# Attention probabilities turned in 32x32 squares on VectorE and placed by DMA, in place of transposes on TensorE

## The chip, the cores and the metric

One core of one Trainium2 chip runs the whole program in one launch. The metric is the device time of that execution in microseconds; the time of a kernel is the median of several runs. One further execution of each kernel is taken with the hardware profiler, and all rows below come from that one.

## The reference

Three blocks in sequence on `x` of 128 sequences x 64 tokens x 160 channels, all in float32. The change touches only the attention of the second and third.

```python
# block 1: cross attention to ctx (128, 64, 256), 20 heads of 8; not touched by the change
def _attention(x, ctx, wq, wk, wv, wo, bo):       # 20 heads of 64
    q, k, v = heads(x @ wq), heads(ctx @ wk), heads(ctx @ wv)
    sim = einsum('bhid,bhjd->bhij', q, k) * 64 ** -0.5
    attn = softmax(sim, axis=-1)
    return merge(einsum('bhij,bhjd->bhid', attn, v)) @ wo + bo
n = layer_norm(x, ln1); x = x + _attention(n, n, a1...)            # self
n = layer_norm(x, ln2); x = x + _attention(n, context, a2...)      # cross
x = geglu_ff(layer_norm(x, ln3)) + x
```

## The kernel before

The 8192 tokens are worked in 16 groups of 512 tokens, eight sequences each. `ip_attention` does block 1, `attention` does the self stage and then the cross stage (32 groups in one run of loops), `feed_forward` the rest. Each engine has its own instruction stream, written out by hand; semaphores count what is done and waits compare with constants or with the loop's group number. There is no planner: what an engine does next is the order of its own `body`.

In `attention`, one group has ten slots s = 0 to 9. In each slot TensorE projects one 128-column piece of the queries, one of the keys and one of the values (each a chain of float32r matmuls: a rounded high part, a low part and a remainder), and ScalarE copies each from its PSUM bank to SBUF. Two slots make a unit, called x or w: four heads of eight sequences, five units a group (`QUADS`). The softmax of a unit, `QuadSoftmax`, runs behind the projections over three more units:

- slot 2(w+1): `score` (64 matmuls of 64x64, two PSUM banks, one copy of them only), then on VectorE `maximum` and `shift` (scores minus maximum, into `e[w % 3]`), then on ScalarE `exponential`, in place.
- slot 2(w+1)+1: on VectorE `add_up` and `invert`, on GpSimd `normalise`, in place.
- slots 2(w+2) and 2(w+2)+1: `transpose` on TensorE, four 128x128 transposes in each of the two, into the one bank `turned`; behind each, `copy` on ScalarE into `probT`.
- slot 2(w+3): `times_values` (64 matmuls of 64x64) reads `probT`; ScalarE's `output` copies the result to `outs`, and `project_out` takes it with `wo` in slots 5 to 7 of the next group.

So a unit of one group ends in the next; slots 0 to 4 hold the ends of the group before. Around that, VectorE also does the layer norm of the next group (`statistics`, `normalise`) and the residual additions (`add`), GpSimd the affine part and the residual's bias, and SP's queue the loads and stores of the tokens: per group one load of the next tile (`ln.load`), one of the context in the cross stage (`load_ctx`), one store and one load of the residual (`load_again`).

PSUM has eight banks: two for scores, two for the product's output, one `turned`, one `y`, and two `proj`, which the three projections share in turn: in slot s queries and values use bank s % 2, keys the other one, and each waits for ScalarE's copy of the one before it in the same bank. In the even slots TensorE's order is queries, (output projection,) scores, values product, keys, transposes, values.

## Time and profile before

| | |
|---|---|
| median of 3 runs | 2759.62 us (2755.65 to 2760.92) |
| the profiled execution | 2757.03 us, span 2755.2 us |
| TensorE matmul busy | 2670.6 us (97%), 39168 instructions |
| VectorE busy | 1415.6 us (51%) |
| ScalarE busy | 1479.5 us (54%) |
| GpSimd busy | 824.2 us (30%) |
| DMA moved | 97.97 MB in 132911 packets |
| mean granted clock of TensorE | 0.990 |

The span runs from the first to the last instruction, and some 1.8 us lie outside it. Busy times of matmuls overlap, since they are pipelined, so a busy share is not the price of an instruction: that is the distance from its start to the start of what follows. Idle time of an engine counts only where the engine is the one that others wait for.

### The profile page before, as it was taken

The page shows a single profiled execution, that of the slowest core. Times are in us where ns is not written, and L with a number is a line of the kernel's source. Part 1 is how long each engine was busy: PE and PEld are TensorE (multiplying, and loading weights), DVE is VectorE, ACT ScalarE, POOL GpSimd, SP SyncE. Part 2 cuts the span into 40 slices and gives each one's busy share as a digit, 9 for nine tenths or more (in the row PEclk, how much of TensorE's full clock was granted, in tenths as well). Part 3 has the DMA queues.
Part 4 walks back from the last instruction along what each step waited for, and adds up shares of the span by engine and source line. Part 5 has one row for each costly group of instructions (what it writes and reads, how often), then busy time and mean ns, then how long its engine had stood idle before and what let it go on. Part 6 is the DMA issues. An engine that isn't in the chain of part 4 may idle for free. (4 is left out here: it accounts for less than half of the span.)

```text
span 2755.2 us, 91619 instructions
## 1 busy us (share of the span) xinstructions
PE 2670.6 (97%) x39168; PEld 2248.2 (82%) x39168; DVE 1415.6 (51%) x2289; ACT 1479.5 (54%) x2638; POOL 824.2 (30%) x584
## 2 busy tenths in 40 slices
PE   7989999899999999999999999999999999989999
PEld 5767777678888888888888888888888888877887
DVE  6997877554444444444545434444444344425554
ACT  6666666556556655666555555555555555532222
POOL 3434434323223232322222222222222222223343
PEclk9999999999999999999999999999999999999999
DMA  2222121210000000100111010000100000002211
GB/s 72 70 68 68 46 68 39 70 40 17 16 19 28 16 16 16 30 16 16 30 42 49 24 33 24 28 24 24 31 24 24 24 24 24 16 12 62 59 58 53
DMA packets 132911, 97.97 MB, mean 36 GB/s; under 512 B 5088, under 2 KB 132576, under 8 KB 132576
## 3 DMA queue, kind: packets, MB, share of 16 engines
q1 hardware_dynamic: 123936, 82.97, 10.3%
q10 hardware_dynamic: 8640, 9.70, 1.2%
q8 instruction: 311, 5.10, 0.7%
q14 instruction: 24, 0.20, 0.0%
HBM read 71.69 MB, written 20.97 MB: 34 GB/s over the span
## 5 line engine op out<-in xcount | busy, mean ns | idle before, releaser
L275 POOL TENSOR_TENSOR att_sm_e<-att_sm_e,att_sm_inverse 128x1024 f32<-128x1024 f32 x160 | 304.8, 1905 | 1437.8 <-DVE att_sm_inverse L258 1437.8
L251 DVE TENSOR_REDUCE att_sm_total<-att_sm_e 128x16 f32<-128x1024 f32 x160 | 195.0, 1219 | 391.1 <-ACT att_sm_e L262 391.0
L795 PE MATMUL att_sm_y<-att_wo,att_outs 128*128 128x160 f32 x2560 | 370.7, 300 | 5.2 <-DVE ln_xo L466 4.4
L795 PEld LDWEIGHTS att_sm_y<-att_wo,att_outs 128*128 128x128 f32 x2560 | 359.8, 191 | 15.0 <-issue 6.3
L631 ACT ACTIVATE att_outs<-att_sm_out 128x512 f32<-128x512 f32 x320 | 177.4, 596 | 340.2 <-PE att_sm_out L783 291.1
L234 DVE TENSOR_REDUCE att_sm_top<-att_sm_scores 128x16 f32<-128x1024 f32 x160 | 195.6, 1223 | 294.8 <-PE att_sm_scores L764 294.2
L618 ACT ACTIVATE att_values<-att_sm_proj 128x512 f32<-128x512 f32 x320 | 191.6, 599 | 253.9 <-PE att_sm_proj L749 253.9
L610 ACT ACTIVATE att_keys<-att_sm_proj 128x512 f32<-128x512 f32 x320 | 191.3, 598 | 176.0 <-PE att_sm_proj L733 175.3
L603 ACT ACTIVATE att_queries<-att_sm_proj 128x512 f32<-128x512 f32 x320 | 189.7, 593 | 93.2 <-PE att_sm_proj L715 93.2
L241 DVE TENSOR_TENSOR att_sm_e<-att_sm_scores,att_sm_top 128x1024 f32<-128x1024 f32 x160 | 195.9, 1224 | 19.4
L764 PEld LDWEIGHTS att_sm_scores<-att_keys,att_queries 64*64 64x64 f32 x10240 | 163.9, 135 | 45.7 <-issue 45.5
L286 PEld LDWEIGHTS att_sm_turned<-identity_sb,att_sm_e 128*128 128x128 f32 x1280 | 159.5, 140 | 48.6 <-issue 2.6
L286 PE MATMUL att_sm_turned<-identity_sb,att_sm_e 128*128 128x128 f32 x1280 | 192.7, 273 | 3.9 <-ACT att_sm_probT L269 2.0
L269 ACT ACTIVATE att_sm_probT<-att_sm_turned 128x512 f32<-128x512 f32 x320 | 190.6, 596 | 3.1 <-PE att_sm_turned L286 3.1
L764 PE MATMUL att_sm_scores<-att_keys,att_queries 64*64 64x64 f32 x10240 | 185.8, 221 | 0.0
L783 PE MATMUL att_sm_out<-att_sm_probT,att_values 64*64 64x64 f32 x10240 | 183.3, 220 | 2.0 <-ACT att_sm_probT L269 1.5
L783 PEld LDWEIGHTS att_sm_out<-att_sm_probT,att_values 64*64 64x64 f32 x10240 | 167.5, 136 | 12.8 <-issue 10.3
L466 DVE TENSOR_TENSOR ln_xo<-att_sm_y,ln_xr 128x160 f32<-128x160 f32 x128 | 41.1, 321 | 264.9 <-PE att_sm_y L795 264.9
L262 ACT ACTIVATE att_sm_e<-att_sm_e 128x1024 f32<-128x1024 f32 x160 | 168.0, 1050 | 1.4 <-DVE att_sm_e L241 1.4
L934 ACT ACTIVATE ff_gate<-ff_gate_p,ff_b_sb 128x512 f32<-128x512 f32 x80 | 55.0, 688 | 176.9 <-PE ff_gate_p L994 176.9
L1233 ACT ACTIVATE ip_probT<-ip_turned 128x512 f32<-128x512 f32 x160 | 96.0, 600 | 64.3 <-PE ip_turned L1474 64.2
L1309 DVE TENSOR_REDUCE ip_top<-ip_scores 128x16 f32<-128x1024 f32 x80 | 97.7, 1221 | 50.0 <-PE ip_scores L1462 49.4
(180 smaller groups left out, 5772.9 us busy)
## 6 DMA issues: line engine op xcount, KB each, us to landing
x<-ln_xo SPq DMA_DIRECT2D x48, 320.0 KB, 2.4
ln_x<-x SPq DMA_DIRECT2D x48, 320.0 KB, 2.9
ln_xr<-x SPq DMA_DIRECT2D x48, 320.0 KB, 3.1
ip_c_x<-in_ctx SPq DMA_DIRECT2D x16, 512.0 KB, 4.8
att_c_x<-in_ctx SPq DMA_DIRECT2D x16, 512.0 KB, 4.0
ip_x<-in_x SPq DMA_DIRECT2D x16, 320.0 KB, 5.6
ln_xr<-in_x SPq DMA_DIRECT2D x16, 320.0 KB, 3.5
out<-ln_xo SPq DMA_DIRECT2D x16, 320.0 KB, 2.4
```

The lines of the kernel that those rows point to most:

```text
L234: dve.tensor_reduce(self.top[:], self.scored_keys(), axis=AX.X, op=ALU.max).then_inc(self.topped, 1)
L241: dve.tensor_tensor(self.e[w % 3][:].rearrange("p r q j -> p (r q) j"), self.scores[:].rearrange("p r (q j) -> p (r q) j", j=64), self.top ...
L251: dve.tensor_reduce(self.total[:], self.e[w % 3][:], axis=AX.X, op=ALU.add).then_inc(self.summed, 1)
L269: act.activation(self.probT[:, z, :, :, :].rearrange("p k c i -> p (k c i)"), self.turned[:], ACT.Copy)\
L275: pool.tensor_tensor(e, e, self.inverse[:].rearrange("p r q -> p (r q)").unsqueeze(2).broadcast_to([P, 16, 64]), ALU.mult).then_inc(self.n ...
L286: last = pe.transpose(self.turned[:, k * P:(k + 1) * P], self.e[w % 3][:, r, first:first + 2, :].rearrange("p q j -> p (q j)"), identity[:])
L603: act.activation(queries[s % RING][:], sm.proj[s % 2][:], ACT.Copy).then_inc(q_in, 1)
L610: act.activation(keys[s % RING][:], sm.proj[(s + 1) % 2][:], ACT.Copy).then_inc(k_in, 1)
L618: act.activation(values[:, t0:t0 + len(pieces), c0:c0 + n], sm.proj[s % 2][:].rearrange("p (t c) -> p t c", c=n), ACT.Copy).then_inc(v_in, 1)
L764: end = pe.matmul(sm.scores[c * 64:(c + 1) * 64, r, tokens], queries[(2 * w + c) % RING][rows, tokens], keys[(2 * w + c) % RING][rows, tok ...
L783: end = pe.matmul(sm.out[c * 64:(c + 1) * 64, b, col:col + 64], values[rows, 2 * z + t, head * 64:(head + 1) * 64], sm.probT[rows, z, k, c ...
L795: end = pe.matmul(sm.y[:, 0:DIM], outs[:, 2 * w + z, block], wo_sb[:, u, :], start=u == 0, stop=u == UNITS - 1)
```

## The change

The transposes on TensorE and the copies on ScalarE are gone. After `normalise`, VectorE turns each 32x32 square of a unit's probabilities in itself (`square`, one instruction per unit, in slot 2(w+2) behind `shift` of the next unit), from `e[w % 3]` into one of the two other e buffers (`squares`). Eight DMAs per unit from SP's queue (`place`), each of 32 partitions x 2 KB, bring the squares to the partitions of their keys in `placed`, of which there is one copy. `times_values` waits for the eight landings (`landed`). So that both halves of a partition range belong to one sequence, the scores are laid out differently: partitions hold two sequences' queries and not two heads' queries, and `score` runs in another order.

With `turned` gone there are three projection banks, one each for queries, keys and values, and each projection waits for the copy of its own kind from the slot before. In slots 2, 4, 6 and 8 `times_values` moves behind the keys; in slot 0 it stays ahead of them. On ScalarE the keys' copy moves ahead of `output`. `shift` of unit w waits for the landing of unit w-2, whose squares lie in the buffer that it writes. SP's loop is written out for all 33 groups, and its order in a group is: place of unit 3 of the group before, the load of the next tile (and context), place of unit 4, of unit 0, of unit 1, the store and the residual's load, place of unit 2.

```diff
+PLACING = 8 * 16
...
         self.scores = pb("scores", 2)
         self.out = pb("out", 2)
-        self.turned = pb("turned")
         self.y = pb("y")
-        self.proj = [pb(f"proj{i}") for i in range(2)]
+        self.proj = [pb(f"proj{i}") for i in range(3)]
         self.top = sb("top", [P, 2, 8])
         self.total = sb("total", [P, 2, 8])
         self.inverse = sb("inverse", [P, 2, 8])
         self.e = [sb(f"e{i}", [P, 2, 8, 64]) for i in range(3)]
-        self.probT = sb("probT", [P, 2, 4, 2, 64])
+        self.placed = sb("placed", [P, 2, 16, 32])
...
     def shift(self, dve, g, w):
-        g3, w3 = (g, w - 3) if w >= 3 else (g - 1, w if w == 2 else w + 3)
+        g2, w2 = before(g, w, 2)
         dve.wait_ge(self.topped, g * QUADS + w + 1)
-        if real(g3):
-            dve.wait_ge(self.transposed, 2 * (g3 * QUADS + w3) + 2)
+        if real(g2):
+            dve.wait_ge(self.landed, PLACING * (g2 * QUADS + w2 + 1))
...
-    def copy(self, act, g, w, z):
-        g1, w1 = before(g, w, 1)
-        act.wait_ge(self.transposed, 2 * (g * QUADS + w) + z + 1)
-        if real(g1):
-            act.wait_ge(self.valued, g1 * QUADS + w1 + 1)
-        act.activation(self.probT[:, z, :, :, :].rearrange("p k c i -> p (k c i)"), self.turned[:], ACT.Copy)\
-           .then_inc(self.copied, 1)
-
     def normalise(self, pool, g, w):
         pool.wait_ge(self.inverted, g * QUADS + w + 1)
         e = self.e[w % 3][:].rearrange("p r q j -> p (r q) j")
         pool.tensor_tensor(e, e, self.inverse[:].rearrange("p r q -> p (r q)").unsqueeze(2).broadcast_to([P, 16, 64]),
                            ALU.mult).then_inc(self.normed, 1)
 
-    def transpose(self, pe, identity, g, w, z):
-        n = 2 * (g * QUADS + w) + z
-        pe.wait_ge(self.normed, g * QUADS + w + 1)
-        if n > 0:
-            pe.wait_ge(self.copied, n)
-        for k in range(4):
-            r, t = divmod(k, 2)
-            first = 4 * z + 2 * t
-            last = pe.transpose(self.turned[:, k * P:(k + 1) * P],
-                                self.e[w % 3][:, r, first:first + 2, :].rearrange("p q j -> p (q j)"), identity[:])
-        last.then_inc(self.transposed, 1)
+    def squares(self, w):
+
+        return self.e[(2, 0, 1, 2, 2)[w]][:].rearrange("p r q j -> p (r q j)").rearrange("p (h n i) -> p h n i", h=2, i=32)
+
+    def square(self, dve, g, w):
+
+        n = g * QUADS + w
+        dve.wait_ge(self.normed, n + 1)
+        if real(before(g, w, 1)[0]):
+            dve.wait_ge(self.landed, PLACING * n)
+        dve.transpose(self.squares(w).rearrange("p h n i -> p n h i"),
+                      self.e[w % 3][:].rearrange("p r q (h j) -> p (r q) h j", h=2)).then_inc(self.squared, 1)
+
+    def place(self, sp, g, w):
+
+        n = g * QUADS + w
+        sp.wait_ge(self.squared, n + 1)
+        if real(before(g, w, 1)[0]):
+            sp.wait_ge(self.valued, n)
+        for b in range(2):
+            for i in range(2):
+                for j in range(2):
+                    to, here = 64 * b + 32 * j, 64 * b + 32 * i
+                    sp.dma_start(self.placed[to:to + 32, i, :, :], self.squares(w)[here:here + 32, j, :, :])\
+                      .then_inc(self.landed, 16)
...
-        c_bank = [sm.y[:], sm.proj[1][:]]
-        x_bank = [sm.proj[0], sm.turned]
+        c_bank = [sm.y[:], sm.proj[2][:]]
+        x_bank = [sm.proj[0], sm.proj[1]]
...
+                for x in range(QUADS):
+                    if front if x >= 2 else tail:
+                        sm.place(sp, *before(g, x, 2))
...
+                    if x == 0 and front and m != GROUPS - 1:
+                        ln.load(sp, x_of[stage], g + 1, n + 1)
+                        if stage:
+                            load_ctx(n + 1)
...
+                    if x == 1 and m == 0 and stage == 1:
+                        sp.wait_ge(v_in, GROUPS * UNITS)
+                        sp.wait_ge(ln.ready, 2 * GROUPS)
+                        loads.plain_loads(sp, plain_late)
+                    if x == 3:
+                        if tail:
+                            done = stage if m != 0 else stage - 1
+                            ln.store(sp, x_of[done + 1], g - 1, g - 1 - done * GROUPS)
+                        if front:
+                            ln.load_again(sp, x_of[stage], g, n)
+
+            for g in range(last + 1):
...
-                act.activation(queries[s % RING][:], sm.proj[s % 2][:], ACT.Copy).then_inc(q_in, 1)
+                act.activation(queries[s % RING][:], sm.proj[0][:], ACT.Copy).then_inc(q_in, 1)
...
-                act.activation(keys[s % RING][:], sm.proj[(s + 1) % 2][:], ACT.Copy).then_inc(k_in, 1)
+                act.activation(keys[s % RING][:], sm.proj[1][:], ACT.Copy).then_inc(k_in, 1)
...
-                               sm.proj[s % 2][:].rearrange("p (t c) -> p t c", c=n), ACT.Copy).then_inc(v_in, 1)
+                               sm.proj[2][:].rearrange("p (t c) -> p t c", c=n), ACT.Copy).then_inc(v_in, 1)
...
                     if front:
                         queries_in(g, s)
+                    if s == 7 and front:
+                        output(g, 0, 1)
+                    if front:
+                        keys_in(g, s)
                     if not late and three:
                         output(*before(g, x, 3), 0)
                         if x != 3:
                             output(*before(g, x, 3), 1)
-                    if s == 7 and front:
-                        output(g, 0, 1)
-                    if front:
-                        keys_in(g, s)
-                    if two:
-                        sm.copy(act, *before(g, x, 2), late)
...
                     if not late and one:
                         sm.maximum(dve, *before(g, x, 1))
                         sm.shift(dve, *before(g, x, 1))
+                    if not late and two:
+                        sm.square(dve, *before(g, x, 2))
                     if late and one:
                         sm.add_up(dve, *before(g, x, 1))
                         sm.invert(dve, *before(g, x, 1))
...
-                cols, bank = slice(u * P, (u + 1) * P), sm.proj[u % 2]
+                cols, bank = slice(u * P, (u + 1) * P), sm.proj[0]
 
                 if u == 0:
                     pe.wait_ge(ln.split, 2 * (g + ln.normed) + 1)
                 else:
-                    pe.wait_ge(k_in, g * UNITS + u)
+                    pe.wait_ge(q_in, g * UNITS + u)
...
-                cols, bank = slice(u * P, (u + 1) * P), sm.proj[(u + 1) % 2]
+                cols, bank = slice(u * P, (u + 1) * P), sm.proj[1]
                 k_hi, k_lo, k_rem = weights[g // GROUPS][1]
-                if g + u > 0:
-                    pe.wait_ge(v_in, g * UNITS + u)
+                if u == 0:
+                    pe.wait_ge(ln.split, 2 * (g + ln.normed) + 2)
+                else:
+                    pe.wait_ge(k_in, g * UNITS + u)
...
-                pe.wait_ge(q_in, g * UNITS + s + 1)
+                if s == 0 and g >= GROUPS:
+                    pe.wait_ge(c_split, 2 * (g - GROUPS) + 2)
+                elif g + s > 0:
+                    pe.wait_ge(v_in, g * UNITS + s)
...
-                        end = pe.matmul(sm.proj[s % 2][:, i * n:(i + 1) * n], w, moving,
+                        end = pe.matmul(sm.proj[2][:, i * n:(i + 1) * n], w, moving,
...
-                for q in range(8):
-                    tokens = slice(q * 64, (q + 1) * 64)
-                    for c in range(2):
+                for c, t in itertools.product(range(2), range(4)):
+                    place = slice((4 * c + t) * 64, (4 * c + t + 1) * 64)
+                    for b in range(2):
+                        tokens = slice((2 * t + b) * 64, (2 * t + b + 1) * 64)
                         for r in range(2):
                             rows = slice(r * 64, (r + 1) * 64)
-                            end = pe.matmul(sm.scores[c * 64:(c + 1) * 64, r, tokens],
+                            end = pe.matmul(sm.scores[b * 64:(b + 1) * 64, r, place],
                                              queries[(2 * w + c) % RING][rows, tokens],
                                              keys[(2 * w + c) % RING][rows, tokens],
                                              start=True, stop=True)
                 end.then_inc(sm.scored, 1)
 
             def times_values(g, w):
-                pe.wait_ge(sm.copied, 2 * (g * QUADS + w) + 2)
+                pe.wait_ge(sm.landed, PLACING * (g * QUADS + w + 1))
...
                                 end = pe.matmul(sm.out[c * 64:(c + 1) * 64, b, col:col + 64],
                                                  values[rows, 2 * z + t, head * 64:(head + 1) * 64],
-                                                 sm.probT[rows, z, k, c, :], start=True, stop=True)
+                                                 sm.placed[rows, :, 8 * r + 4 * c + 2 * z + t, :], start=True, stop=True)
...
                 if real(g - 1):
-                    if part == 0:
-                        pe.wait_ge(k_in, g * UNITS)
-                    else:
-                        pe.wait_ge(sm.copied, 2 * (g * QUADS - 2))
+                    pe.wait_ge(k_in if part else q_in, g * UNITS)
...
                     if s == 0 and front:
                         project_queries(g, s)
-                    if not late and three:
+                    if s == 0 and tail:
                         times_values(*before(g, x, 3))
                     if front:
                         project_keys(g, s)
-                    if two:
-                        sm.transpose(pe, identity, *before(g, x, 2), late)
+                    if s in (2, 4, 6, 8) and three:
+                        times_values(*before(g, x, 3))
```

## Rows read from the trace of the kernel before

**Rows 1.** Busy time by stretch: the two attention stages; columns are window, length, engines, clock, DMA
```profile
480.00:2440.00 1960.00, 1942.06 (x29360) 1663.55 (x29359) 877.76 (x1427) 1086.47 (x1873) 519.87 (x352) 1.00 0.09 26
```

**Rows 2.** List of waits, 700 to 2400 us: who waits for whom, us, times, longest
```profile
PEld att_sm_proj L733 <- ACT att_values L618: 17.9, 83, 0.3
```

**Rows 3.** Costliest groups, whole execution: busy us, mean ns, idle before
```profile
L275 POOL TENSOR_TENSOR att_sm_e<-att_sm_e,att_sm_inverse 128x1024 f32<-128x1024 f32 x160 | 304.8, 1905 | 1437.8 <-DVE att_sm_inverse L258 1437.8
...
L286 PE MATMUL att_sm_turned<-identity_sb,att_sm_e 128*128 128x128 f32 x1280 | 192.7, 273 | 3.9 <-ACT att_sm_probT L269 2.0
```

**Rows 4.** Timeline, TensorE, an odd slot of self attention: start us, duration us
```profile
1011.70 0.60 PE L286 MATMUL att_sm_turned<-identity_sb,att_sm_e 128*128 128x128 f32 x4
1012.10 0.50 PE L749 MATMUL att_sm_proj<-self_w_hi,ln_hi 128*128 128x512 f32 x1
1012.43 0.40 PE L749 MATMUL att_sm_proj<-self_w_hi,ln_lo 128*128 128x512 f32 x1
1012.66 0.40 PE L749 MATMUL att_sm_proj<-self_w_lo,ln_hi 128*128 128x512 f32 x1
```

**Rows 5.** Timeline, TensorE, the even slot behind it
```profile
1013.83 0.40 PE L715 MATMUL att_sm_proj<-ln_hi,self_w_rem 128*128 128x512 f32 x1
1014.16 1.16 PE L764 MATMUL att_sm_scores<-att_keys,att_queries 64*64 64x64 f32 x64
1015.14 1.11 PE L783 MATMUL att_sm_out<-att_sm_probT,att_values 64*64 64x64 f32 x64
1016.18 0.50 PE L733 MATMUL att_sm_proj<-ln_hi,self_w_hi 128*128 128x512 f32 x1
...
1017.21 0.60 PE L286 MATMUL att_sm_turned<-identity_sb,att_sm_e 128*128 128x128 f32 x4
1017.57 0.48 PE L749 MATMUL att_sm_proj<-self_w_hi,ln_hi 128*128 128x512 f32 x1
```

**Rows 6.** Timeline, VectorE, slots 0 and 2 of the same group
```profile
1005.80 1.23 DVE L234 TENSOR_REDUCE att_sm_top<-att_sm_scores 128x16 f32<-128x1024 f32 x1
...
1015.39 1.22 DVE L234 TENSOR_REDUCE att_sm_top<-att_sm_scores 128x16 f32<-128x1024 f32 x1 [2.20 <-PE att_sm_scores L764]
1016.75 1.22 DVE L241 TENSOR_TENSOR att_sm_e<-att_sm_scores,att_sm_top 128x1024 f32<-128x1024 f32 x1
1017.89 0.32 DVE L389 BATCH_NORM_STATS2 ln_stats<-ln_x 128x6 f32<-128x160 f32 x1
```

**Rows 7.** Timeline, SP's queue at the start of attention (three starts left out)
```profile
502.50 0.34 SPq L103 DMA_DIRECT2D ln_gain<-in_ln_g  x1
...
504.33 0.66 SPq L547 DMA_DIRECT2D att_c_x<-in_ctx  x1
505.10 1.54 SPq L369 DMA_DIRECT2D ln_x<-x  x1
```

**Rows 8.** DMA issues: count, KB each, median us from issue to landing
```profile
ln_x<-x SPq DMA_DIRECT2D x48, 320.0 KB, 2.9
...
att_wo<-in_a_wo SPq DMA_DIRECT2D x2, 800.0 KB, 7.5
...
cross_stage<-in_a_wv ACTq DMA_DIRECT2D x8, 160.0 KB, 2.1
```

**Rows 9.** Timeline, TensorE: scores and values products of slots 8, 0 and 4
```profile
995.24 1.16 PE L764 MATMUL att_sm_scores<-att_keys,att_queries 64*64 64x64 f32 x64
...
1004.00 1.16 PE L764 MATMUL att_sm_scores<-att_keys,att_queries 64*64 64x64 f32 x64
...
1006.25 1.16 PE L783 MATMUL att_sm_out<-att_sm_probT,att_values 64*64 64x64 f32 x64
...
1023.90 1.25 PE L783 MATMUL att_sm_out<-att_sm_probT,att_values 64*64 64x64 f32 x64
```

**Rows 10.** Timeline, TensorE, cross attention: scores of slot 2, product of slot 4
```profile
1939.92 1.16 PE L764 MATMUL att_sm_scores<-att_keys,att_queries 64*64 64x64 f32 x64
...
1951.45 1.11 PE L783 MATMUL att_sm_out<-att_sm_probT,att_values 64*64 64x64 f32 x64
```

## What the change does to the time, predicted

> **What bounds the kernel now.** I first read the windows by stage. In the two attention stages (480 to 2440 us) TensorE is busy 1942 of 1960 us, and VectorE 878, ScalarE 1086, GpSimd 520 [rows 1]. So TensorE's order of work sets the pace there, and any of its matmuls that goes away is worth something if nothing else becomes late. The list of waits agrees: the largest wait of TensorE for another engine between 700 and 2400 us is 17.9 us, for ScalarE's evacuation of the value bank [rows 2]. The long waits on that list are of the other engines, for TensorE.
>
> **Removed: the transposes.** The costliest groups show 1280 transposes with 192.7 us busy [rows 3]. That is not their price, because a matmul's record overlaps its neighbours'. The price is the distance between starts. In a late (odd) slot the block of four starts at 1011.70 and the value projection at 1012.10: 0.40 us [rows 4]; in an early (even) slot 1017.21 to 1017.57: 0.36 us [rows 5]. There are 160 of each: 160 x 0.40 + 160 x 0.36 = 122 us. The 320 ScalarE copies that go with them are off the path, as ScalarE idles 45% of the window.
>
> **Smaller changes of TensorE's order.** (a) Behind a block, the first value matmul takes 0.33 us, the next 0.23 [rows 4]. Four of five odd slots lose this 0.10 (in slot 5 an output projection stands between): 128 x 0.10 = 13 us gained. (b) With a bank each for queries, keys and values, the key projection no longer waits for the value bank: between 0 and 17.9 us; I take the middle, 9. (c) In slots 2, 4, 6 and 8 the values product moves from directly behind the scores to behind the keys. Now the fp32 pieces stand together: scores to product 0.98 us, product to keys 1.04, and queries' last to scores 0.33 where 0.23 is usual [rows 5, 4]. Parted, the scores pay the 0.06 too and the product the 0.10: 128 x 0.16 = 20 us lost. The other order of the score matmuls keeps four alternating 64x64 corners and the other reading of the probabilities keeps 64 columns; I count both at nothing, since TensorE has the same number of equal pieces. Sum of TensorE's own work: 122 + 13 + 9 - 20 = 124 us saved; without (a) and (b) 102, without (c) 144.
>
> **Added: VectorE's squares.** 160 instructions over 128x1024. The trace has none. Nearest below and beside: VectorE takes 1.22 us over 1024 elements a partition, reading PSUM [rows 6]; above: GpSimd's 1.905 us over the same tile from SBUF to SBUF [rows 3]. I take 1.22, the same engine. 160 x 1.22 = 195 us on an engine that has 1080 us idle in the window; hidden as load, but it stands in a chain.
>
> **Added: the DMAs.** Each unit (four heads, eight sequences; 160 of them) brings its squares to `placed` by eight pieces of 64 KB from SP. Five consecutive starts on that queue run from 502.50 to 504.33: 0.46 us apart [rows 7], so the eighth starts 3.2 us behind the first. The shortest landing in the list, 2.1 us for 160 KB, is what I take for a piece of 64 KB; above stands 2.9 us for 320 KB [rows 8]. I count the eighth landed 5.3 us after the first starts. SP's other transfers: the store and the residual's load stand between the places of units 1 and 2, and wait for slot 7's additions, while unit 2's squares come only in slot 8, so they hold up nothing. The next tile's load and the context's now stand behind unit 3's eight pieces. In the group shown these pieces would be out at 1013.2 (1004.00 + 1.80 + 1.36 + 1.14 + 1.22 + eight starts of 0.46) [rows 6, 9], the tile lands some 3.5 us later (start and 2.9), at 1016.7, and the statistics that need it stand at 1017.89 with a square newly ahead of them: covered by 2 us, and if that cover went, the wait would be the add-up's and not yet TensorE's.
>
> **The new wait.** TensorE's product for unit w needs the landing, and the squares of w come on VectorE behind maximum and shift of unit w+1. So from the scores of w+1 to the product of w there is a chain: scores to maximum 1.23, to shift 1.36, to the next instruction 1.14 [rows 5, 6], the square 1.22, two hand-overs of 0.07 (scores end at 1015.32, maximum starts at 1015.39), seven starts 3.2, landing 2.1: 10.4 us. The shift itself waits for the landing of w-1, as TensorE's product in the same slot does, so it is late only where TensorE already is; behind it on VectorE wait square, statistics and add-up.
> What TensorE has to do in that time, self attention [rows 5, 9]:
> Slots 2 to 4: scores 1014.16 to product 1023.90, 9.74 us. Less two blocks (0.76) and 0.2 of first matmuls, plus the keys now ahead of the product (1.03) and two times 0.16: 10.1. Short by 0.3.
> Slots 8 to 0: 995.24 to 1006.25, 11.0; less 0.96, plus 0.16: 10.2. Short by 0.2.
> Slots 0 to 2: 1004.00 to 1015.14, 11.1; less 0.96, plus 1.19: 11.4, where the maximum starts 1.80 instead of 1.23 after the scores [rows 6], so the chain is 11.0. Enough.
> In slots 4 to 6 and 6 to 8 output projections of ten matmuls stand between as well, which leaves more time than the first two cases have.
> In cross attention keys and values have six matmuls instead of four: 1939.92 to 1951.45 is 11.53 [rows 10]; less 0.8, plus 1.03 + 0.46 + 0.32: 12.5, which leaves 2.1 us. So the stall is 16 groups x 0.5 = 8 us, all in self attention. Call d what the chain is longer than 10.4. Each us of d costs two stalls a group, 32 us, and above 2.1 the same again in cross attention.
> At the very end, where nothing covers them, the square and the pieces replace two blocks and two copies: at most 6.7 us (square, hand-overs, pieces), once; I take 3.
>
> **Sum.** The profiled execution took 2757.0 us (span 2755.2). 2757.0 - 124 + 8 + 3 = 2644. The median of the three runs is 2.6 above that execution, so I say 2646 for a median. This measurement can tell about 0.2% from no change.
>
> **Rivals.**
> Pieces at the rate of the loads. Between the 320 KB load (2.9 us) and the 800 KB load (7.5 us) lie 480 KB and 4.6 us [rows 8]: 0.61 us for 64 KB, more than the 0.46 of a start. Then the eighth lands 1.05 us later: d = 1.05, 34 us, 2678; with a square of 1.9 us as well d = 1.7, 2699. For it: the longest loads of the trace. Against it: they carry 640-byte rows from memory, these pieces 2 KB rows inside SBUF.
> Pieces that hold each other up, and a slower kernel. Break-even is where the stalls eat the 121 us: 8 + 32 d + 32 (d - 2.1) = 121, d = 2.8, that is a piece every 0.86 us. The trace has such a thing: behind the weight loads the context's load and the next one start 0.77 us apart, and the latter's issue lasts 1.54 us [rows 7]. At 1.1 us a piece, between the two, d = 4.5: 8 + 144 + 77 = 229, 2865. Against it: that queue held an 800 KB load, here only pieces of 64 KB.
> The Trainium skill (DMA: Bandwidth & Descriptors, sections Rules for kernel authors and Bandwidth) speaks for this rival: transfers to separate partition halves serialize and one over 128 partitions should be used, and 64 KB keep the engines 0.95 us. An estimate by it, with the 0.95 us as the distance of the pieces, is d = 3.4 and about 2797; the rows above show no two such transfers, and the 0.46 us between starts say only how fast they can be handed over.
> No gain: the transposes only filled time in which TensorE would have had to wait for another engine. Then it stays at 2757, give or take the 11 us of stalls and end. Against it: in these stages 1942 of 1960 us are busy and the largest wait is 17.9 us.
>
> **How the numbers follow.** My forecast (d between -1 and 0.7) 0.50; pieces at the loads' rate or a longer square 0.27; pieces that hold each other up 0.15; no gain 0.05; 0.03 for a greater gain. The low end is the sum without (c) and without stalls, 2757 - 144 + 3 = 2616. The high end takes in the second case up to a d of 2.6: 2644 + 32 x 2.6 + 32 x 0.5 = 2743. Outside lie the third case and the fourth, 0.20. For the likeliest case alone 2616 to 2668. Faster: 0.50 + 0.27 + 0.03, less 0.01 for the part of the second case near break-even, 0.79; same 0.05; slower 0.16.
>
> **What the new profile would show.** Right: groups of the self stage 3 to 4 us shorter, no transposes on TensorE, VectorE 195 us busier, pieces starting 0.46 us apart and landing in about 2 us, TensorE waiting for the DMA of `placed` under 1 us in slots 4 and 0 of self attention and nowhere in cross. Wrong: a landing that comes later than 5.3 us after the first start, a square near 2 us, or a wait of TensorE for the landing of several us in every group; above 2.8 us of lateness the kernel is slower.

## The result, and the profile after

The changed kernel takes 2733.99 us (2729.21 to 2735.43), the kernel before beside it 2759.88: ratio 0.9906, 95% interval 0.9889 to 0.9923. The forecast was 2646, so the sign held and 88 of the 114 us it promised did not come. The profiled execution has a span of 2733.5 us. Of all runs below one, of the kernel with four pieces, took 3553.74 us at a mean granted clock of 0.655 and is left out of that kernel's ratio.

Over the two attention stages, which [rows 1] show for before, TensorE is now visibly idle. The columns are window, length, busy time of TensorE, its weight loads, VectorE, ScalarE and GpSimd, TensorE's clock, DMA share, GB/s.

```profile
480.00:2415.00 1935.00, 1861.20 (x28016) 1558.84 (x28018) 1046.11 (x1575) 924.66 (x1560) 523.68 (x355) 0.99 0.28 69
```

74 of 1935 us without a matmul, where it was 18 of 1960; the mean granted clock is 0.99, where it was 1.00; the DMAs' share rose from 0.09 to 0.28. To see where the time went, I measure from the first transposes of one group's tokens on TensorE to those of the group 16 later, and from there to the first transposes of the feed-forward. The last two columns are experiments below; each column is one profiled execution:

| us, from the traces | before | after | no pieces (e2) | no pieces, products together (e6) |
|---|---|---|---|---|
| 16 self groups | 894.7 | 911.7 | 845.1 | 827.2 |
| 16 cross groups and the end | 1086.4 | 1052.8 | 1035.9 | 1013.8 |

So the whole gain lies in cross attention (34 us), and self attention became 17 us slower, though it lost the same transposes. The list of waits says why; first the self stage of the changed kernel, then its cross stage from the third group on (columns as in [rows 2]).

```profile
PEld att_sm_out L802 <- DMA att_sm_placed<-att_sm_e: 67.4, 37, 2.9
PE att_sm_out L802 <- DMA att_sm_placed<-att_sm_e: 53.1, 34, 2.5
DVE att_sm_e L243 <- DMA att_sm_placed<-att_sm_e: 34.1, 30, 2.3
...
PEld att_sm_out L802 <- DMA att_sm_placed<-att_sm_e: 1.2, 3, 0.5
```

The first two rows are one wait, seen by the weight load and by the matmul behind it: the values product waits for the pieces, 53 us in self attention, 1 us in those 14 groups of cross. In [rows 2] the largest wait for another engine was 17.9 us over both stages. One such wait on TensorE, slots 2 to 4 of a self group (start, duration; the bracket is idle time before):

```profile
1016.79 1.16 PE L783 MATMUL att_sm_scores<-att_keys,att_queries 64*64 64x64 f32 x64
1017.88 0.50 PE L748 MATMUL att_sm_proj<-ln_hi,self_w_hi 128*128 128x512 f32 x1
...
1018.69 0.40 PE L748 MATMUL att_sm_proj<-ln_hi,self_w_rem 128*128 128x512 f32 x1
1019.01 1.16 PE L802 MATMUL att_sm_out<-att_sm_placed,att_values 64*64 64x64 f32 x64
1020.11 0.50 PE L767 MATMUL att_sm_proj<-self_w_hi,ln_hi 128*128 128x512 f32 x1
...
1026.85 0.40 PE L748 MATMUL att_sm_proj<-ln_hi,self_w_rem 128*128 128x512 f32 x1
1029.27 1.27 PE L802 MATMUL att_sm_out<-att_sm_placed,att_values 64*64 64x64 f32 x64 [2.02 <-DMA att_sm_placed<-att_sm_e]
1030.48 0.79 PE L767 MATMUL att_sm_proj<-self_w_hi,ln_hi 128*128 128x512 f32 x1
1031.07 0.63 PE L767 MATMUL att_sm_proj<-self_w_hi,ln_lo 128*128 128x512 f32 x1
1031.49 0.63 PE L767 MATMUL att_sm_proj<-self_w_lo,ln_hi 128*128 128x512 f32 x1
```

The chain that ends at 1029.27, on VectorE (maximum and shift answer to [rows 6]):

```profile
1018.02 1.22 DVE L236 TENSOR_REDUCE att_sm_top<-att_sm_scores 128x16 f32<-128x1024 f32 x1 [1.78 <-PE att_sm_scores L783]
1019.48 1.22 DVE L243 TENSOR_TENSOR att_sm_e<-att_sm_scores,att_sm_top 128x1024 f32<-128x1024 f32 x1 [0.24 <-DVE att_sm_top L236]
1020.62 1.24 DVE L282 STREAM_TRANSPOSE att_sm_e<-att_sm_e 128x1024 f32<-128x1024 f32 x1
...
1029.25 1.22 DVE L243 TENSOR_TENSOR att_sm_e<-att_sm_scores,att_sm_top 128x1024 f32<-128x1024 f32 x1 [1.84 <-DMA att_sm_placed<-att_sm_e]
```

Behind the square, SP's queue (answering to [rows 7]): the burst of eight starts of the unit before, and that of this one:

```profile
1010.74 4.94 SPq L295 DMA_DIRECT2D att_sm_placed<-att_sm_e  x8
...
1021.88 5.91 SPq L295 DMA_DIRECT2D att_sm_placed<-att_sm_e  x8
```

And the row of DMA issues (answering to [rows 8]):

```profile
att_sm_placed<-att_sm_e SPq DMA_DIRECT2D x1280, 64.0 KB, 2.0
```

From scores to square everything is within 0.1 us of the forecast (1.23, 1.46, 1.14, 1.24), and the median landing of a piece, 2.0 us, is too. The eight starts are not: they take 4.94 us in the first row, (4.94 - 0.59) / 7 = 0.62 from start to start, and 5.91 in this unit, where one start alone took 1.6. Over all 160 units the median from the first start to the eighth is 4.36 us, which is 0.62 from start to start, where the prediction had 0.46, and a start occupies SP for 0.59 us. The eighth piece lands 6.4 us after the first start in the median unit.

The bursts that TensorE waits for are worse than that median. Of the 53 us, 47 lie in slots 4 and 0; in the 31 bursts behind these two products the last landing comes 7.3 us after the first start in the median, and over 6.8 us after it in 23 of them: there a start lasts up to 1.75 us instead of 0.59, or a landing takes up to 3.7 us instead of 2.0. In slot 0, where the burst lands after 6.34 us, the wait is 0.9 us, as the chain is then 11.3 us long and TensorE has 10.4 us of work beside it; so of the 47 us some 28 (31 times 0.9, an estimate) are the plain starts and some 19 the late landings. The trace's packets show what goes with the latter: all 23 late bursts, and all 30 starts of over 0.8 us among the 1280, ran beside a 16 KB packet of the queue that loads instructions (300 in the whole execution, about 1 us each); of the 1159 starts with none beside them not one took over 0.8 us. No run takes these packets away, so that they are the cause is not shown.

Behind the wait the projections start 0.42 us apart instead of 0.23. The windows around it show the granted clock in the column behind the busy times (columns as in the first fence):

```profile
1029.20:1030.40 1.20, 1.13 (x64) 1.09 (x64) 1.15 (x2) 0.00 (x0) 0.00 (x0) 0.91 0.00 0
1030.40:1031.00 0.60, 0.60 (x9) 0.50 (x2) 0.60 (x2) 0.40 (x1) 0.00 (x0) 0.50 0.00 0
...
1036.00:1040.00 4.00, 4.00 (x29) 3.74 (x28) 1.07 (x3) 0.60 (x1) 1.65 (x1) 1.00 0.20 47
```

0.50 is the lower level, 1.2 GHz, granted shortly after TensorE had waited 2.02 us; from 1036 on it is back at 2.4. In the whole self stage TensorE spends 44 us at that level, and 12 in the kernel without pieces: half of the 32 between, 16 us, is lost time that no row calls a wait (an estimate: work at half the clock takes twice as long). With the 53 us of waits that makes 69, and the self stage is 66.6 us longer than without pieces (911.7 less 845.1).

In cross attention the order is the same and nothing waits:

```profile
1934.39 1.16 PE L783 MATMUL att_sm_scores<-att_keys,att_queries 64*64 64x64 f32 x64
1935.48 0.73 PE L748 MATMUL att_sm_proj<-att_c_hi,cross_w_hi 128*128 128x512 f32 x2
...
1937.08 1.16 PE L802 MATMUL att_sm_out<-att_sm_placed,att_values 64*64 64x64 f32 x64
1938.17 0.73 PE L767 MATMUL att_sm_proj<-cross_w_hi,att_c_hi 128*128 128x512 f32 x2
```

A group there takes 62.7 us instead of 65.8: 3.1 are saved, which would be 100 us over 32 groups. That is TensorE's own gain by the change as it stands. At the end of attention, last scores to last product, 12.0 us became 19.8:

```profile
2423.32 1.16 PE L783 MATMUL att_sm_scores<-att_keys,att_queries 64*64 64x64 f32 x64
...
2434.64 1.98 PE L802 MATMUL att_sm_out<-att_sm_placed,att_values 64*64 64x64 f32 x64 [7.99 <-DMA att_sm_placed<-att_sm_e]
2443.14 1.99 PE L802 MATMUL att_sm_out<-att_sm_placed,att_values 64*64 64x64 f32 x64 [6.52 <-DMA att_sm_placed<-att_sm_e]
```

### The profile page after: what moved, and what is told of

Same layout as the page of the kernel before. It is cut to its first block and busy times, and to the rows that moved or that the text cites. A ratio compares the mean times of both kernels' runs of the same rounds, so it can differ in the third digit from the quotient of the medians.

```text
span 2733.5 us, 89300 instructions
## 1 busy us (share of the span) xinstructions
PE 2584.9 (95%) x37888; PEld 2140.2 (78%) x37888; DVE 1584.7 (58%) x2449; ACT 1313.7 (48%) x2318; POOL 824.5 (30%) x584
## 5 line engine op out<-in xcount | busy, mean ns | idle before, releaser
L814 PEld LDWEIGHTS att_sm_y<-att_wo,att_outs 128*128 128x128 f32 x2560 | 362.7, 191 | 19.8 <-issue 9.3
L802 PEld LDWEIGHTS att_sm_out<-att_sm_placed,att_values 64*64 64x64 f32 x10240 | 169.2, 138 | 131.1 <-DMA att_sm_placed<-att_sm_e 89.2
L802 PE MATMUL att_sm_out<-att_sm_placed,att_values 64*64 64x64 f32 x10240 | 191.7, 225 | 72.4 <-DMA att_sm_placed<-att_sm_e 72.3
L282 DVE STREAM_TRANSPOSE att_sm_e<-att_sm_e 128x1024 f32<-128x1024 f32 x160 | 197.5, 1234 | 4.4 <-DMA att_sm_placed<-att_sm_e 4.4
L767 PE MATMUL att_sm_proj<-cross_w_hi,att_c_hi 128*128 128x512 f32 (+1 forms) x384 | 114.5, 379 | 0.0
L748 PE MATMUL att_sm_proj<-att_c_hi,cross_w_hi 128*128 128x512 f32 x320 | 112.5, 433 | 0.0
```

Of the source, the lines that this page charges most:

```text
L282: dve.transpose(self.squares(w).rearrange("p h n i -> p n h i"), self.e[w % 3][:].rearrange("p r q (h j) -> p (r q) h j", h=2)).then_inc(s ...
L802: end = pe.matmul(sm.out[c * 64:(c + 1) * 64, b, col:col + 64], values[rows, 2 * z + t, head * 64:(head + 1) * 64], sm.placed[rows, :, 8 * ...
L814: end = pe.matmul(sm.y[:, 0:DIM], outs[:, 2 * w + z, block], wo_sb[:, u, :], start=u == 0, stop=u == UNITS - 1)
```

## The experiments

Theory A: the missing gain lies in the chain scores, maximum, shift, square, eight starts, landing, product, because the starts on SP are slow. Rival B: the pieces slow each other by their bytes. Rival C: TensorE's own saving is smaller than thought.

**The square first.** On VectorE the square goes ahead of maximum and shift, so that it no longer waits for the next unit's scores.

```diff
+                    if not late and two:
+                        sm.square(dve, *before(g, x, 2))
                     if not late and one:
                         sm.maximum(dve, *before(g, x, 1))
                         sm.shift(dve, *before(g, x, 1))
-                    if not late and two:
-                        sm.square(dve, *before(g, x, 2))
```

> VectorE turns the squares of unit w ahead of the maximum and shift of unit w+1 and not behind them; nothing else. Theory A (the chain from scores through maximum, shift, square, eight pieces and landing is some 11.4 us long and TensorE stalls for it in self attention, 73 us in all): the chain loses the 2.5 us of maximum and shift, the stalls are gone, self groups take about 53 us and not 57.4; 2655 to 2672 us. Theory C (TensorE's own new order eats the gain, switches between fp32 and float32r above all): nothing of that changes; 2720 to 2740 us.

2679.39 us (2677.09 to 2684.24), ratio 0.972 [0.9701, 0.9739]. 55 us come back from moving one line; the upper end forecast by A was 7 us too low, and C is out as the main cause. What is left, in the waits of its self stage:

```profile
DVE att_sm_e L282 <- DMA att_sm_placed<-att_sm_e: 46.2, 32, 2.9
...
PE att_sm_out L802 <- DMA att_sm_placed<-att_sm_e: 9.5, 14, 1.5
```

TensorE's wait fell from 53.1 to 9.5 us. The square now waits for the landing of the unit before it, whose squares it would overwrite: the burst is still long, but it stands beside TensorE's work.

**No pieces.** VectorE writes the squares into `placed` itself; half of them stand at the wrong rows.

```diff
-            dve.wait_ge(self.landed, PLACING * (g2 * QUADS + w2 + 1))
+            dve.wait_ge(self.squared, g2 * QUADS + w2)
...
-            dve.wait_ge(self.landed, PLACING * n)
-        dve.transpose(self.squares(w).rearrange("p h n i -> p n h i"),
+            dve.wait_ge(self.valued, n)
+        dve.transpose(self.placed[:].rearrange("p h n i -> p n h i"),
...
-                    if front if x >= 2 else tail:
-                        sm.place(sp, *before(g, x, 2))
...
-                pe.wait_ge(sm.landed, PLACING * (g * QUADS + w + 1))
+                pe.wait_ge(sm.squared, g * QUADS + w + 1)
```

> VectorE writes its squares straight into the tile that the values product reads, and no piece is moved by DMA (so half of the squares do not reach the rows of their keys; the same instructions on TensorE, ScalarE, VectorE and GpSimd). This is the kernel without the price of pieces and landing. Theory A: no stall is left in self attention, and the end of attention is some 6 us shorter; 2650 to 2668 us. Theory C: 2715 us or more.

2652.53 us (2648.22 to 2657.6), ratio 0.9612 [0.9594, 0.9629], as A said. Pieces and landings cost 81 us of the changed kernel. What the change saves on TensorE, with its square still in place, is 105 to 107 us, not 124, so theory C holds 17 to 19 of the 88 us that did not come.

**Half of the bytes, same starts.** Eight pieces of 1 KB rows; half of each square stays behind.

```diff
-                    sp.dma_start(self.placed[to:to + 32, i, :, :], self.squares(w)[here:here + 32, j, :, :])\
+                    sp.dma_start(self.placed[to:to + 32, i, 0:8, :], self.squares(w)[here:here + 32, j, 0:8, :])\
```

> Eight pieces as before, but only the first half of each row, 1 KB and not 2 KB (half of the probabilities are not moved; the product reads the moved half twice). If each issue on SP costs its 0.63 us whatever it moves: starts stay 0.63 us apart, and the time is 2725 to 2737 us. If the bytes set the pace of the pieces: starts 0.46 us apart or less, the chain 1.2 us shorter or more, 2700 us or less.

2721.0 us (2716.93 to 2727.35), ratio 0.986 [0.984, 0.9881]. Starts stay 0.62 us apart, a landing takes 1.8 us instead of 2.0. The 13 us gained are 4 more than A allowed, and far from what B needs.

**Half of the starts, same bytes.** Four pieces of 64 partitions; half of the squares stand at the wrong rows.

```diff
-PLACING = 8 * 16
+PLACING = 4 * 16
...
+                half = slice(64 * b, 64 * b + 64)
+                sp.dma_start(self.placed[half, i, :, :], self.squares(w)[half, i, :, :]).then_inc(self.landed, 16)
```

> Four pieces of 64 partitions and 128 KB in place of eight of 32 partitions and 64 KB: the same bytes (rows stay in their partitions, so half of the squares are misplaced). If the issue is what costs: starts still about 0.63 us apart, the fourth lands 2.5 us earlier than the eighth did, no stalls; 2655 to 2675 us. If the bytes set the pace: starts 1.25 us apart, the chain some 0.6 us shorter, 2710 to 2725 us.

2665.39 us (three of its four runs lie between 2664.51 and 2665.66), ratio 0.9662 [0.9642, 0.9681]. The row of issues of the kernel with half of the bytes, that of this one, and one burst of this one:

```profile
att_sm_placed<-att_sm_e SPq DMA_DIRECT2D x1280, 32.0 KB, 1.8
```

```profile
att_sm_placed<-att_sm_e SPq DMA_DIRECT2D x640, 128.0 KB, 2.3
```

```profile
1001.95 2.38 SPq L294 DMA_DIRECT2D att_sm_placed<-att_sm_e  x4
```

A piece of twice the bytes starts at the same distance ((2.38 - 0.60) / 3 = 0.59) and lands 0.3 us later. At these sizes the number of starts sets the price and the bytes hardly count; B is out. For larger pieces that can change: within a burst (1011.90 to 1016.90 us of the changed kernel) the DMA engines are 0.45 busy at 105 GB/s, and with pieces of 128 KB (1002.90 to 1005.60) they are 0.88 busy at 193 GB/s.

The Trainium skill (DMA: Bandwidth & Descriptors, section Rules for kernel authors) says that transfers to separate partition halves serialize, and that many small ones should be coalesced. On the first the trace agrees that pieces follow one another on the engines, as the packets of a 64 KB piece lie within 0.44 us (median) of the 0.62 between starts; but that is not what paces them. The prediction's estimate of 2797 took 0.95 us a piece, which the page (section Bandwidth) has for 64 KB loaded from memory; here the measurement decides, 0.62. The second rule is borne out, with 69 us for half of the starts.

**SP's groups in loops.** In attention the changed kernel's store and load also start more slowly than before (0.58 and 0.53 us where it was 0.40 and 0.37), and its SP code is written out, so I put the loops back (with one empty instruction of SP a unit).

```diff
+        if not isinstance(n, int):
+            sp.nop(nofuse=True)
...
-            for g in range(last + 1):
-                body(g, min(g // GROUPS, 1), g - min(g // GROUPS, 1) * GROUPS, g < last, g > 0)
+            over_stages(sp, body)
```

> Edit: the changed kernel with SP's groups in loops again, as the kernel before has them, in place of 33 groups written out; nothing is left out. In the changed kernel the store and the load that both kernels share start slower within attention than before (issue 0.58 and 0.53 us against 0.40 and 0.37), and at the old rate again in the feed-forward. Theory L: the written-out code makes each start slow; then a piece issues in about 0.40 us, starts are 0.43 apart, eight pieces are out 1.3 us earlier, which is worth two stalls of 1.3 in each of 16 groups: 2685 to 2705 us. Theory P: a piece inside SBUF costs 0.59 us to issue, whatever the code around it: starts stay 0.62 apart and the time within 8 us of 2734.

2738.58 us (2731.97 to 2743.78), ratio 0.9924 [0.9897, 0.9951], which overlaps the changed kernel's interval.

```profile
1007.08 4.96 SPq L297 DMA_DIRECT2D att_sm_placed<-att_sm_e  x8
...
1022.38 0.39 SPq L379 DMA_DIRECT2D ln_x<-x  x1
```

My theory L fell: the load is back at 0.39 us, the pieces stay at 0.59 and 0.62 apart.

**An address from a register.** What still set the quick transfers apart was that a loop works out their address.

```diff
-        self.placed = sb("placed", [P, 2, 16, 32])
+        self.placed = sb("placed", [P, 33, 32])
...
-                    sp.dma_start(self.placed[to:to + 32, i, :, :], self.squares(w)[here:here + 32, j, :, :])\
+                    sp.dma_start(self.placed[to:to + 32, bass.ds(16 * i + g % 2, 16), :], self.squares(w)[here:here + 32, j, :, :])\
```

> Edit: the changed kernel with SP's groups in loops (2738.6 us, pieces 0.622 us apart, while the loop's store and loads took 0.37 to 0.40 to issue instead of 0.47 to 0.58), and the pieces' destination now an address that SP works out in a register, 128 bytes further in every other group; the product reads it there. Nothing is left out. Theory R: a start is slow where its address is a constant in the instruction; then a piece issues in about 0.40 us, starts are 0.5 apart with the register work between them, and the time is 2705 to 2722. Theory P: 0.59 us is the price of a start from SBUF to SBUF; starts are then about 0.7 apart, the eighth 0.6 us later, and the time 2745 to 2765.

2741.33 us (2735.07 to 2754.91), ratio 0.9943 [0.9921, 0.9966]; a start still takes 0.59 us, and starts are 0.63 apart. R is out. P is right about the start and 4 us too high on the time, as the register work mostly hides between starts. So 0.59 us belongs to these starts from SBUF to SBUF, whatever the code around them. Why they cost more than the 0.37 to 0.40 us of the loop's loads and stores stays open: these differ from the pieces in memory, partitions and row length at once.

**The products together again.** In the kernel without pieces, where no landing can be late, the values product goes back behind the scores in slots 2 to 8.

```diff
-                    if s == 0 and tail:
+                    if not late and three:
                         times_values(*before(g, x, 3))
...
-                    if s in (2, 4, 6, 8) and three:
-                        times_values(*before(g, x, 3))
```

> Edit: the kernel with the squares straight into placed and no DMA (2652.5 us; half of the squares then stand at the wrong rows) with one thing undone: the values product stands directly behind the scores in slots 2, 4, 6 and 8 again, as before the change. Prediction's term (c): 128 x 0.16 = 20 us back, so 2632. Theory S, from the blocks of the cross stage (scores 5.02 to 5.46 us a group, product 5.28 to 5.46, keys 14.87 to 15.08): 0.83 us in each of 32 groups, 27 us, so 2622 to 2630. Theory N: the parting costs nothing, 2648 to 2656.

2612.04 us (2610.21 to 2623.3), ratio 0.9461 [0.9433, 0.949]: 40 us, twice the prediction's (c) and half as much again as S. One slot:

```profile
1006.24 1.16 PE L781 MATMUL att_sm_scores<-att_keys,att_queries 64*64 64x64 f32 x64
1007.22 1.11 PE L800 MATMUL att_sm_out<-att_sm_placed,att_values 64*64 64x64 f32 x64
1008.26 0.50 PE L746 MATMUL att_sm_proj<-ln_hi,self_w_hi 128*128 128x512 f32 x1
...
1009.05 0.39 PE L746 MATMUL att_sm_proj<-ln_hi,self_w_rem 128*128 128x512 f32 x1
1009.28 0.40 PE L765 MATMUL att_sm_proj<-self_w_hi,ln_hi 128*128 128x512 f32 x1
```

Scores to product 0.98, product to keys 1.04, the last of the keys to the values 0.23. Parted, in the row of slot 2 above, these are 1.09 (scores to keys), 0.32 (keys' last to product) and 1.10 (product to values), and the first value matmul then takes 0.33 until the next starts. From the scores to the second value matmul it is 3.65 us parted and 3.27 together, and over 128 slots 40 / 128 = 0.31 us on average, where the prediction had 0.16. Each entry into and each exit from these blocks costs some 0.1 us, and parted there are four in a slot instead of two; the scores block itself is 0.11 longer. That it is the passage between float32 and float32r is not shown: the output projection, float32 too, is entered from the queries at the usual 0.23 us (1033.62 to 1033.85 in the changed kernel).

**The same in the changed kernel**, with its pieces and the square behind the shift.

```diff
-                    if s == 0 and tail:
+                    if not late and three:
                         times_values(*before(g, x, 3))
...
-                    if s in (2, 4, 6, 8) and three:
-                        times_values(*before(g, x, 3))
```

> Edit: the changed kernel with the values product directly behind the scores again in slots 2, 4, 6 and 8; nothing is left out. Theory S plus chain: the parting's 40 us (2652.5 less 2612.0 where nothing waits for a transfer) come back, but the product asks for the landing 1.1 us earlier; slots 4 and 0 already wait and slot 2 has 0.4 us to spare, so two of three products that matter are 1.1 us later in each of 16 self groups (35 us), the third about 0.8 (13 us), and cross attention, with 1 us to spare, stays free: 2734 - 40 + 48 = 2742, 2728 to 2755. Rival: the wait is already set by the loop of landing, shift and square and does not grow: 2690 to 2705.

2744.55 us (2732.55 to 2751.76), ratio 0.9949 [0.9929, 0.9969]: the sum named, 2742, and not the rival's 2690 to 2705. Its self stage:

```profile
PEld att_sm_out L802 <- DMA att_sm_placed<-att_sm_e: 78.8, 37, 3.7
PE att_sm_out L802 <- DMA att_sm_placed<-att_sm_e: 71.7, 36, 3.5
```

TensorE waits 71.7 us instead of 53.1, and spends 65 us at the lower clock instead of 44. Moving the product paid 40 us to hide about 50. That the sum came out is in part luck. Against the kernels without pieces, self attention now loses 101 us where it was 67, and cross attention with the end 35 where it was 17: so 34 and 18 us more, where I had 48 and none.

**The transposes' price.** The kernel before, with each block of transposes issued twice.

```diff
-        for k in range(4):
+        for k in (0, 1, 2, 3) * 2:
```

> Edit: the kernel before, with each block of four transposes issued twice over; the second turns the same data into the same places. Theory A, the transposes are paid for by TensorE start by start: the prediction's 122 us more, 2870 to 2885 beside 2757 to 2760. Rival, they fill time in which TensorE would wait anyway: less than 40 us more, below 2800.

2892.01 us (2881.45 to 2894.05), ratio 1.0468 [1.0432, 1.0504]: 132 us for 320 more blocks, 0.41 a block, and 7 us above the range of A.

```profile
1021.75 1.04 PE L286 MATMUL att_sm_turned<-identity_sb,att_sm_e 128*128 128x128 f32 x8
1022.54 0.48 PE L749 MATMUL att_sm_proj<-self_w_hi,ln_hi 128*128 128x512 f32 x1
```

Eight take 0.79 us from start to start of what follows, four took 0.36 [rows 5]. They were paid for in full; the no-gain rival is out.

**The square first, and loops.**

```diff
-            for g in range(last + 1):
-                body(g, min(g // GROUPS, 1), g - min(g // GROUPS, 1) * GROUPS, g < last, g > 0)
+            over_stages(sp, body)
...
+                    if not late and two:
+                        sm.square(dve, *before(g, x, 2))
                     if not late and one:
                         sm.maximum(dve, *before(g, x, 1))
```

> Edit: the square ahead of maximum and shift (2679.4 us alone) together with SP's groups in loops; nothing is left out. Theory L: starts about 0.43 apart; most of the 20 us in which TensorE still waited for placed goes, and the square's wait for the landing shrinks by 1.3 us a unit: 2652 to 2668. Theory P: starts stay 0.62 apart, 2674 to 2685.

2682.91 us (2678.02 to 2685.52), ratio 0.9717 [0.9686, 0.9748]; no different from the square first alone, as P says.

**That, and the products together.**

```diff
-                    if s == 0 and tail:
+                    if not late and three:
                         times_values(*before(g, x, 3))
...
-                    if s in (2, 4, 6, 8) and three:
-                        times_values(*before(g, x, 3))
```

> Edit: as the run before, and the values product directly behind the scores again in slots 2, 4, 6 and 8; nothing is left out. Theory S with L: 20 to 27 us are given back by the products standing together, and the product comes 1 us earlier, which the shorter burst covers: 2626 to 2645. With P the landing is late by about 1 us more in three slots of the self groups, which eats the gain: 2665 to 2690.

2644.76 us (2641.99 to 2648.62), ratio 0.9585 [0.9555, 0.9616]: the fastest kernel here that leaves nothing out, 89 us under the changed kernel. The reason given for a time below 2645, quicker starts, did not come: they stayed slow (0.65 apart), so P's 2665 or more was wrong as well. The early square covers them. Its self stage takes 851.3 us; VectorE and TensorE in two slots of it:

```profile
1011.65 1.23 DVE L282 STREAM_TRANSPOSE att_sm_e<-att_sm_e 128x1024 f32<-128x1024 f32 x1
...
1020.71 1.25 DVE L282 STREAM_TRANSPOSE att_sm_e<-att_sm_e 128x1024 f32<-128x1024 f32 x1 [1.26 <-POOL att_sm_e L269]
```

```profile
1011.30 1.16 PE L784 MATMUL att_sm_scores<-att_keys,att_queries 64*64 64x64 f32 x64
1012.28 1.11 PE L803 MATMUL att_sm_out<-att_sm_placed,att_values 64*64 64x64 f32 x64
...
1022.79 1.11 PE L803 MATMUL att_sm_out<-att_sm_placed,att_values 64*64 64x64 f32 x64
```

The square at 1011.65 has 11.1 us until the product at 1022.79, and needs 1.2 for itself and 6.6 from the first start to the last landing (median of this run), some 8.

**Two queues.** In that kernel, four of the eight pieces from ScalarE's queue.

```diff
-                        sm.place(sp, *before(g, x, 2))
+                        sm.place(sp, *before(g, x, 2), (0,))
...
+                    if not late and two:
+                        sm.place(act, *before(g, x, 2), (1,))
                     if not late and one:
                         sm.exponential(act, *before(g, x, 1), 64 ** -0.5)
```

> Edit: the kernel with the square first, SP in loops and the product behind the scores (2644.8 us); four of the eight pieces of a unit now go from ScalarE's queue, ahead of the exponential. Nothing is left out. Theory A, the burst of eight starts on one queue is what is left of the price: the last piece starts 2.5 us earlier, most of the 24 us that the self groups still lose to the kernel without pieces come back, 2618 to 2630. Theory E: ScalarE's four starts (2.4 us a unit) delay its evacuations and the exponential, and TensorE waits for these: 2645 to 2690.

2818.13 us (2812.03 to 2820.91), ratio 1.0216 [1.0185, 1.0246]: slower than before, and much slower than even E said. ScalarE in one slot, then TensorE's largest wait for another engine from 498 to 1410 us, most of the self stage:

```profile
1020.55 2.65 ACTq L297 DMA_DIRECT2D att_sm_placed<-att_sm_e  x4
1023.32 1.06 ACT L264 ACTIVATE att_sm_e<-att_sm_e 128x1024 f32<-128x1024 f32 x1 [2.19 <-issue]
1024.28 0.58 ACT L617 ACTIVATE att_queries<-att_sm_proj 128x512 f32<-128x512 f32 x1
```

```profile
PEld att_sm_proj L731 <- ACT att_queries L617: 65.2, 31, 3.7
```

The four starts occupy ScalarE for 2.65 us; the exponential and the next queries' evacuation come after them, and with one bank for queries TensorE waits for the latter. Its matmuls waited 76 us for the queries' copies in the self stage where it was 8 in the run before, and that stage became 92 us longer. The Trainium skill (DMA: Bandwidth & Descriptors, section Rules for kernel authors) says that spreading DMAs over issuing engines only saves sequencer issue time; here it moved 2.6 us of issue a unit from an idle sequencer to one that TensorE waits for.

## Why the prediction was wrong

The step that failed is the chain: "Five consecutive starts on that queue run from 502.50 to 504.33: 0.46 us apart", so "I count the eighth landed 5.3 us after the first starts", so "the stall is 16 groups x 0.5 = 8 us". Starts are 0.62 apart; the last piece lands 6.4 us after the first start in the median unit and 7.3 in the bursts that slots 4 and 0 wait for; and the waits in self attention are 53 us with 16 more lost to the clock. The measured time lies inside the stated range only because its upper end was taken from the first rival.

- *TensorE sets the pace; the transposes are worth 122 us.* Right: doubling them cost 132.
- *(a) first value matmul 13 us, (b) banks 9 us.* Right in sum, not shown one by one. Without pieces and with the products together the change saves 148 us (2760.15 less 2612.04), where transposes, (a) and (b) were 144. A cross group then takes 61.3 instead of 65.8 us, 4.5 less; ten blocks at the 0.41 of the doubling are 4.1 of it, which leaves 0.4 for (a) and (b), 13 us over 32 groups.
- *(c) parting the products 20 us.* The step was right and the term too small: it is 40. I had charged the scores and the product, and not that the keys' last matmul and the first of the values each pay too.
- *The square 1.22 us.* Right, as the changed kernel's groups by line in the window above show (as in [rows 3]: busy us, mean ns, idle before):

```profile
L282 DVE STREAM_TRANSPOSE att_sm_e<-att_sm_e 128x1024 f32<-128x1024 f32 x157 | 193.8, 1234 | 0.0
```

- *Starts 0.46 us apart.* Wrong, as above. The row I took was of loads from memory [rows 7], among them one start of 0.66 us; nothing there went from SBUF to SBUF. With 1.15 us more (7 x 0.62 less 3.2), the prediction's own 32 us for each us of d gives 37 more: the first rival's longer burst and nearly its d of 1.05. But it named the bytes, and it is the starts.
- *Each us costs 32 us.* Too little: 8 + 37 = 45, measured 67 in self attention. The formula lacked the clock after a wait (16 us) and the late landings (some 19). That 45 stands so near the 47 us waited in slots 4 and 0 is luck: without late landings it would have been some 28, as TensorE had 10.4 us of work there and not 10.1 and 10.2.
- *Landing about 2 us.* Right for the median piece (2.0), not for the last of a burst, which the product waits for: it was late in 23 of the 31 bursts above.
- *Slots 2 to 4 and 8 to 0 are the ones that wait; cross attention has 2.1 us to spare.* Right in place: from its third group on, cross attention waits 1 us.
- *The end, 3 us.* It was 7.8, above even the bound of 6.7: the last products wait 8.0 and 6.5 us for landings with nothing beside them.
- *Pieces that hold each other up; no gain.* Neither came: the median landing stayed at 2.0 us, and without the pieces 105 us were there to be had.

In sum, from the prediction's 2646 to 2734: 20 us for (c), 59 for the waits and the clock in self attention (67 less 8), 7 in the first two cross groups (67.8 us each instead of 64.3; the cause was not followed), and 5 at the end. That is 91 beside the 88 measured, and runs of this kernel lie some 6 us apart.

## What to carry to other kernels

Count small transfers by their starts on the queue, and take the price of a start from a transfer of the same kind: between SBUF and SBUF it was half as much again as the loads'. Where something waits for the last of several transfers, take the last landing and not the median one (7.3 us here, not 6.4). When a chain of waits is about as long as the work that covers it, look for what in it waits for nothing it needs: the square stood behind another unit's maximum and shift, and moving it was worth 55 us. And when a wait does reach TensorE, it can cost more than its length, because the granted clock can halve behind it: here 53 us of waits brought some 16 us more.

## What the runs showed of the hardware

A start of a piece from SBUF to SBUF takes 0.59 us on SP and 0.61 on ScalarE, the same for 32, 64 and 128 KB, for 32 and 64 partitions, in a loop and written out, with a constant or a register's address, where loads and stores of 320 KB take 0.37 to 0.40 in a loop. It occupies the issuing engine for that time. At 0.62 us from start to start and 2.0 us to the median landing, about three such pieces are under way at a time. Every start of over 0.8 us in the changed kernel (30 of 1280), and every one in the run with the square first (68 of 1280), ran beside a 16 KB packet of the instruction queue. VectorE turns 32x32 squares of float32 over 128x1024 in 1.23 us, where maximum and shift over the same elements take 1.22.
